# ScalarE's casts of the summed x operands, moved from the end of one group into the next one

**Trace summary.** How to read it: one execution, slowest core, us unless ns; L and a number is a source line. 1 busy time by engine, 2 the same in 40 slices (tenths; PEclk the granted TensorE clock), 3 DMA queues, 4 the chain that set the end, 5 groups by cost and what they waited for, 6 DMA issues and landing times. The chain is left out here.

```text
span 794.5 us, 9817 instructions
## 1 busy us (share of the span) xinstructions
PE 776.8 (98%) x3382; PEld 637.2 (80%) x3382; DVE 555.4 (70%) x646; ACT 410.4 (52%) x564; POOL 366.8 (46%) x328
## 2 busy tenths in 40 slices
PE   8999999799999999999999999999999999989998
PEld 5887878588888888888888888888888888867886
DVE  6899467875766666666666665766576656688985
ACT  5665355455555655555555555556555545542330
POOL 0134174446554654455346545653555365423443
PEclk9999999899999999999999999999999999989999
DMA  9596963075624561466046515641663256338934
GB/s 335 218 381 279 338 207 94 16 291 170 219 110 145 180 227 51 146 212 212 26 153 218 208 32 185 228 157 45 222 210 121 75 197 219 132 82 314 387 123 154
DMA packets 66738, 145.35 MB, mean 183 GB/s; under 512 B 4864, under 2 KB 41728, under 8 KB 64384
## 3 DMA queue, kind: packets, MB, share of 16 engines
q1 hardware_dynamic: 66688, 144.72, 51.3%
HBM read 102.76 MB, written 41.94 MB: 182 GB/s over the span
## 5 line engine op out<-in xcount | busy, mean ns | idle before, releaser
L443 PE MATMUL bank<-t_hi,s_hi 128*128 128x512 f32 x1116 | 437.9, 392 | 12.4 <-ACT r L593 9.6
L447 PE MATMUL bank<-t_lo,s_hi 128*128 128x512 f32 x1124 | 439.5, 391 | 0.2 <-DVE t_lo L690 0.2
L449 PE MATMUL bank<-t_hi,s_lo 128*128 128x512 f32 x1116 | 435.9, 391 | 0.0
L443 PEld LDWEIGHTS bank<-t_hi,s_hi 128*128 128x128 f32 x1116 | 210.9, 189 | 60.6 <-ACT r L593 10.8
L447 PEld LDWEIGHTS bank<-t_lo,s_hi 128*128 128x128 f32 x1124 | 212.3, 189 | 44.3 <-DVE t_lo L690 0.7
L449 PEld LDWEIGHTS bank<-t_hi,s_lo 128*128 128x128 f32 x1116 | 210.8, 189 | 44.0
L953 POOL TENSOR_TENSOR r<-r 128x512 f32<-128x512 f32 x70 | 109.9, 1571 | 270.4 <-ACT r L605 270.4
L816 DVE TENSOR_REDUCE sums<-cs 128x128 f32<-128x1024 f32 x128 | 155.4, 1215 | 74.3 <-ACT cs L624 69.6
L800 DVE TENSOR_TENSOR cs<-bank,r 128x512 f32<-128x512 f32 x70 | 48.4, 691 | 87.2 <-PE bank L449 86.9
L957 POOL TENSOR_TENSOR cs<-r 128x512 f32<-128x512 f32 x70 | 92.6, 1323 | 23.3 <-issue 18.1
L949 POOL TENSOR_TENSOR acc<-acc,bias_all 128x128 f32<-128x128 f32 x128 | 58.1, 476 | 85.2 <-DMA acc<-acc_kept 85.2
(11 more groups left out here) (53 smaller groups left out, 354.8 us busy)
## 6 DMA issues: line engine op xcount, KB each, us to landing
s_hi<-s_hi_kept SPq DMA_DIRECT2D x30, 896.0 KB, 5.0
s_lo<-s_lo_kept SPq DMA_DIRECT2D x30, 896.0 KB, 6.8
t_lo_in<-beta_p SPq DMA_DIRECT2D x16, 1024.0 KB, 7.2
s_lo_in<-x_p SPq DMA_DIRECT2D x16, 512.0 KB, 5.1
acc_kept<-cs SPq DMA_DIRECT2D x16, 512.0 KB, 5.4
acc<-acc_kept SPq DMA_DIRECT2D x64, 128.0 KB, 5.3
acc_kept<-acc SPq DMA_DIRECT2D x64, 128.0 KB, 1.8
s_hi_kept<-s_hi SPq DMA_DIRECT2D x8, 896.0 KB, 6.7
```

The source lines that it names most:

```text
L443: nc.tensor.matmul(to, s_hi[:, slot, s_op, cols], hi[:, k, :], start=start, stop=False, skip_group_check=True)
L447: nc.tensor.matmul(to, s_hi[:, slot, s_op, cols], lo[:, k, :], start=False, stop=False, skip_group_check=True)
L449: return nc.tensor.matmul(to, s_lo[:, slot, s_op, cols], hi[:, k, :], start=False, stop=stop, skip_group_check=True)
```

**Timings so far.**

| what | before |
|---|---|
| median of 3 runs | 797.54 us (797.26 to 799.69) |
| the profiled execution: its own time, its span | 796.32 us, 794.5 us |
| TensorE matmul busy | 776.8 us (98%), 3382 matmuls |
| VectorE busy | 555.4 us (70%) |
| ScalarE busy | 410.4 us (52%) |
| GpSimd busy | 366.8 us (46%) |
| ScalarE cast of x, 128x1792 (L572) | x16, mean 1698 ns |
| ScalarE copy into `r1` (L593) | x78, mean 586 ns |

**Computes.**

```python
B, N, H, L = (2048, 512, 1024, 8)            # r_x is B x N, beta is H x L x N, W is H x N
s = jnp.einsum('bn,hln->bhl', x, beta)
ssq = jnp.einsum('bn,hln->bhl', x * x, beta * beta)
fm = 0.5 * jnp.sum(s * s - ssq, axis=-1)
y = fm + x @ W.T + b                         # all float32
```

**Patch.** In the loop over groups 2 to 71 the casts of the summed x operands leave the place behind the steps on beta, in the group of the sums. They are now issued in the group of the low part, behind the squares of the second row and ahead of the copy into `r5`. The last pass (groups 72 to 79) and the casts for groups 2 and 3 ahead of the loop stay as they were.

```diff
             for g in range(DIRECT, FIRST_Q):
                 copy_r1(g)
                 if g > FIRST_MAIN:
                     square_row2(g - 1)
+                if g > DIRECT:
+                    for other in groups_for(SPLIT_IN, g):
+                        split_s(other)
                 copy_r5(g)
                 copy_r7(g)
                 for other in groups_for(SUMMED_IN, g):
@@
                 take_c11(g)
                 for s in steps_in(g):
                     step(g // PAIRS + 1, s)
-                for other in groups_for(SUMMED_IN, g):
-                    split_s(other)
                 if g >= FIRST_MAIN:
                     square_12(g)
```

**Outcome.** The edit saved 0.84% of the run time.

| what | before | after |
|---|---|---|
| median | 797.26 us (794.51 to 799.69, 5 runs) | 789.54 us (788.76 to 790.73, 5 runs) |
| ratio, 95% interval | | 0.9916 [0.9902, 0.9931] |
| profiled execution: its time, its span | 796.32, 794.5 us | 789.54, 787.8 us |

By the ratio the kernel is 6.7 us faster (0.0084 times 797.26), and the two profiled spans differ by the same 6.7 us. The medians differ by 7.7 us, but these five executions of the kernel before were on the long side: beside the experiments it took 795.82 us (median of 31) and 796.12 us (median of 9). The gains of the experiments are reckoned by their ratios from these two medians, and not from 797.26 us.

The account below looks back on a forecast made before the run. TensorE, busy 98% of the span, was taken as the bound. P3 starting 1.7 us (group 13) and 2.5 us (group 71) earlier, possible clock gains and group 6's 0.3 us made 4.5 to 6.5 us: 792.3 us, range 789.8 to 795.8.

Parts of the forecast that it names:

- The copy comes only 1.1 us earlier: Group 13: with the cast moved, the copy into r1 waits for VectorE's addition ending at 145.09, against the cast's 146.2.
- The gain adds up over a pair of groups: Group 12's tail ends 1.0 us earlier, x loads earlier; copy into r1 about 2.0 us earlier in group 13, 2.9 in 71.
- a possible addition of 0.9 to 1.2 us at each place: Behind the gaps in groups 13 and 71: 0.9 to 1.2 us more at each if the clock falls less.
- P3 waits about 1.7 us behind P2: The moved cast delays the copy into r5; net, P3 starts 1.7 us earlier in group 13, 2.5 in group 71.
- The other casts fall where ScalarE has slack: Casts other than those at the two long gaps, groups 13 and 71: claimed to fall in ScalarE's slack; no size given.
- group 6's small wait, 0.3 us, goes: Group 6: TensorE's small wait for r1, 0.3 us, was to disappear.
- the size of group 13: Group 13: P3 starts 1.7 us earlier net, with 0.9 to 1.2 us more if the clock falls less.

**Why the prediction was right in direction, and where its sizes were off.**

**The main cause.** The kernel became 6.7 us faster (ratio 0.9916 [0.9902, 0.9931]) because ScalarE's casts no longer stand ahead of the copies into `r1` that TensorE waits for. TensorE's two long gaps, in groups 13 and 71, shrank (5.47 to 2.31 us, and 3.82 us to two of 1.35 and 1.37), and its clock fell for a shorter time behind the first and not at all behind the second. To price both, take what the distance between the starts of neighbouring matmuls has above the usual 0.227 us. Around group 13 it sums to 7.98 us before and 4.74 after: waits went from 5.63 to 3.19 us, slow matmuls cost 2.35 and then 1.55. Around group 71 it sums to 6.91 and 3.59: the waits changed by only 0.4 us (3.98 to 3.59), the slow matmuls went from 2.93 us to none. So of about 6.6 us, 2.8 are waits and 3.7 the clock. With only the casts for groups 14 and 15 moved, which act on group 13, the kernel was 2.1 us faster; with only those for 72 and 73, which act on group 71, it was 4.1 us faster. These sums are from one execution of each kernel, but the clock differs over all executions: its mean over an execution was 0.996 to 1.000 in the five of the change and 0.989 to 0.996 in the 40 of the kernel before that ran beside the experiments. Why a gap of a given length lowers the clock or not stays open.

**Direction and place: right.** The prediction had TensorE as the bound, and the gain at the waits for the copy into `r1` in groups 13 and 71. Between groups 16 and 69 nothing changed (0.01 us).

**"The copy comes only 1.1 us earlier" for the cast directly ahead of it, since the squares also wait for VectorE's addition behind the same sums: the mechanism right, the size a little high.** With only the second cast of each pair moved, the copy began 0.99 us sooner behind that addition in both groups (1.25 us behind its start instead of 2.24). Reckoned from the copies of groups 11 and 69, ahead of the moved casts, it came 0.67 us earlier in group 13 and 0.77 in group 71, and the kernel was 1.9 us faster.

**"The gain adds up over a pair of groups": right, and under-sized in group 13.** The prediction let the first cast of a pair end the tail of group 12 1.0 us earlier, and the next x be loaded so much earlier. The first cast alone was worth 2.40 us there, the second 0.95. The prediction had the copy 2.0 us earlier in group 13; it came 2.75 us earlier. What it left out is how long VectorE's closing addition into acc takes, behind which the next x is loaded. Before, it began behind GpSimd's addition into `r5` and took 1.39 us. VectorE and GpSimd of the kernel before:

```profile
133.70 1.39 DVE L822 SCALAR_TENSOR_TENSOR acc<-sums,acc 128x256 f32<-128x256 f32 x1
```

```profile
133.51 1.29 POOL L953 TENSOR_TENSOR r<-r 128x512 f32<-128x512 f32 x1 [5.54 <-ACT r L605]
```

The same two of the kernel after:

```profile
132.68 0.42 DVE L823 SCALAR_TENSOR_TENSOR acc<-sums,acc 128x256 f32<-128x256 f32 x1
```

```profile
134.08 1.31 POOL L954 TENSOR_TENSOR r<-r 128x512 f32<-128x512 f32 x1 [5.67 <-ACT r L605]
```

The order turned, and the addition took 0.42 us: it began 1.02 us earlier and ended 1.99 us earlier, of which 0.2 us had been gained ahead of this place. The load of the next x behind it was issued at 133.58 instead of 135.57, and VectorE's own next step began at 133.02 instead of 135.01. Both count: with the loads of x alone issued earlier and all casts in their old place, groups 12 to 15 gained only 1.23 us. The Trainium skill, in "SBUF — State Buffer", section "SBUF: two separate sides", says that a VectorE instruction with two SBUF inputs and a GpSimd instruction that reads SBUF use one port pair, and whichever starts first has it for the whole instruction. The trace agrees: started 0.19 us behind GpSimd's instruction, the addition ended 0.29 us behind it.

**Group 71: the time was right, the parts were not, so that they added up is in part luck.** The prediction had the copy into `r1` 2.9 us earlier and 2.5 to 3.7 us in all. The copy came 2.08 us earlier, since two of VectorE's steps ahead of it now began just behind an instruction of GpSimd and were slowed (the subtraction 3.12 instead of 2.01 us, the first sum 1.26 instead of 0.42), and the place gained 3.27 us, almost all from the clock, which the prediction had only as a possible addition of 0.9 to 1.2 us at each place. The clock is not proportional to the casts: moving the first casts alone gained 0.94 us here, the second alone 0.71, both 3.27, because only both left no gap behind which the clock falls. Loading x earlier with all casts in their old place left one gap of 1.63 us, kept the clock and gained 4.55 us here.

**"P3 waits about 1.7 us behind P2" for the copy into `r5`, which the moved cast now delays: partly right, and hardly a cost.** P3 waited 1.37 us in group 71; in group 13 it began only 0.3 us late (0.72 us behind the matmul before it, where 0.427 is usual at the lower clock). With the casts behind the copies into `r5` and `r7` these waits went, and the two places gained only 0.14 and 0.21 us more; groups that an edit leaves alone differ by up to 0.37 us between two traces.

**"The other casts fall where ScalarE has slack": right; "group 6's small wait, 0.3 us, goes": it went, without a gain.** One of 0.38 us for the low part of x, at 68.53, came in its place, and groups 2 to 11 changed by -0.04 us.

**The step that failed** is the size of group 13. The whole sum, "4.5 to 6.5 us", with a forecast 5.2 us below the kernel before, met a gain of 6.7 us [5.5, 7.8]. Group 13 was put at 1.7 us with the clock falling as before, and at 2.6 to 2.9 if it fell less; it gave 3.25. The waits there fell by 2.4 us (5.63 to 3.19) instead of 1.7, since VectorE's closing addition no longer began behind GpSimd's (so the trace shows it; no run tests the addition by itself). The shorter time at the lower clock gave 0.8 us, a little under the 0.9 to 1.2 that the forecast had only as a possibility. The median of 789.54 us lies 0.26 us below the range that was given; as a gain, that range is 1.7 to 7.7 us below the 797.54 us known then, and holds the 6.7.

**What to carry to other kernels.**

When a cast or a copy is moved out of an in-order engine's path, look at what stands behind it on that path and waits for the same producer: its own duration overstates the first step (1.0 us for a 1.7 us cast), while a load issued behind that path carries the gain into the next group. Price a gap of TensorE with the slow matmuls behind it, and ask whether the shorter gap keeps the clock: two halves of a change can be worth 0.9 and 0.7 us alone and 3.3 together. Before moving the cast, ask why its input is late: with all casts in their old place, issuing five loads of x ahead of the store of acc gave 789.73 us, as fast as moving the casts (789.54).

**What the runs showed of the hardware.**

- In the profiled executions the granted clock stayed at 1.00, the 2.4 GHz level, behind gaps of 1.63 us (two kernels), and behind two gaps of 1.35 and 1.37 us with 1.65 us of work between them. Behind gaps of 2.31, 2.33, 2.35, 2.76 us and longer it fell to 0.50, the 1.2 GHz level. How many matmuls ran at 0.50 did not go by the gap: 13 behind one of 3.01 us, 7 behind one of 4.73.
- The clock is not the same in every execution of one kernel. In ten of the kernel with only the first cast of each pair moved, its mean was 0.991 to 1.000, and the time 797.36 us at the lowest mean and 790.38 us at the highest. So the lengths above are no sure bounds.
- At 0.50 the matmuls with 512 columns started 0.427 us apart (147.86, 148.28, 148.71, 149.14 in the kernel before), at 1.00 they did so 0.227 us apart. "TensorE: Matmul & The Clock Gate" in the Trainium skill, section "Wait — 56ns, not 53.3ns?", has 426.7 and 215.7 ns for as many columns: the first agrees, the second is 11 ns under this trace, and the measurement decides.
- A VectorE instruction that begins just behind a GpSimd one is longer by about what is left of it: besides the addition above, the subtraction of 128x1792 took 3.12 instead of 2.01 us, and a 128x256 sum 2.50 instead of 0.42.
